# The first chunk of a fused attention block's projections: x on the sync engine's queue, products by tiles, identity products ahead

### What does this kernel compute?

```python
# x, ctx: (4, 1024, 512); 16 heads of 32
Q = heads(layernorm(x), Wq, bq); K = heads(ctx, Wk, bk); V = heads(ctx, Wv, bv)
scores = Q @ K.T / sqrt(32) + adj
scores = where(mask == 0, -inf, scores)
out = softmax(scores) @ V @ Wo.T + bo
x = x + tanh(g_xattn) * out
x = x + tanh(g_ffn) * ffn(layernorm(x))   # three coupling cycles on 512 features
```

### What was edited?

In the first chunk, the load of x moves from Pool's queue to the sync engine's, behind the two bias loads and a wait for the third context tile. The key products go tile by tile over all four accumulators instead of accumulator by accumulator. TensorE runs ten products of the identity with itself before them, into the bank of the transposes. VectorE normalizes x before it makes the low part of Wv, and the parts of Wq are made after those of the keys. Pool issues the second chunk's x and context before the first mask tile. The waits for x count anew.

```diff
--- before.py
+++ after.py
@@ -206,6 +206,7 @@
         b_loaded = sem("p_b_loaded")
         gate_loaded = sem("p_gate_loaded")
         x_loaded = sem("p_x_loaded")
+        first_x_loaded = sem("p_first_x_loaded")
         c_loaded = sem("p_c_loaded")
         c_tile_loaded = [sem(f"p_c_tile_loaded{t}") for t in range(ET)]
         wk_tile_loaded = [sem(f"p_wk_tile_loaded{t}") for t in range(ET)]
@@ -246,7 +247,6 @@
             make_identity(pool, ident, id_filled, id_ready)
             pool.memset(minus_half[:], -0.5).then_inc(id_filled, 1)
             pool.wait_ge(c_tile_loaded[ET - 2], 16)
-            pool.dma_start(x_raw[:], x[0:CH].rearrange("(t p) e -> p t e", p=P)).then_inc(x_loaded, 16)
             for n, array in ((1, WvT), (2, WqT)):
                 pool.dma_start(w_raw[n][:], array.rearrange("(t p) f -> p t f", p=P)).then_inc(w_loaded[n], 16)
             pool.wait_ge(id_filled, 2)
@@ -279,8 +279,6 @@
                 pool.dma_start(v_first[:], v_all[0:S, 0:P].rearrange("(t p) f -> p t f", p=P)).then_inc(first_loaded, 16)
 
             inverse_std(0)
-            pool.wait_ge(w_lo_ready, 2 * ET)
-            mask_tile(0)
             for c in range(1, NCH):
                 if c == 4:
                     first_group()
@@ -288,6 +286,9 @@
                 pool.dma_start(x_raw[:], x[ds(c * CH, CH), :].rearrange("(t p) e -> p t e", p=P)).then_inc(x_loaded, 16)
                 pool.wait_ge(c_lo_ready, ET * c)
                 pool.dma_start(c_raw[:], ctxT[ds(c, 1)].rearrange("a (t p) s -> p (a t) s", p=P)).then_inc(c_loaded, 16)
+                if c == 1:
+                    pool.wait_ge(w_lo_ready, 2 * ET)
+                    mask_tile(0)
                 inverse_std(c)
                 mask_tile(c)
 
@@ -300,6 +301,8 @@
             with nc.allow_non_contiguous_dma(reason="a bias of one element per partition"):
                 sp.dma_start(bias_q[:], bq.rearrange("(t p) -> p t", p=P)).then_inc(b_loaded, 16)
                 sp.dma_start(bias_k[:], bk.rearrange("(t p) -> p t", p=P)).then_inc(b_loaded, 16)
+                sp.wait_ge(c_tile_loaded[ET - 2], 16)
+                sp.dma_start(x_raw[:], x[0:CH].rearrange("(t p) e -> p t e", p=P)).then_inc(first_x_loaded, 16)
                 sp.dma_start(bv_rows[:], bv.partition_broadcast(P)).then_inc(b_loaded, 16)
                 sp.dma_start(small.gate_x[:], g_xattn.partition_broadcast(P)).then_inc(gate_loaded, 16)
                 sp.dma_start(small.gate_f[:], g_ffn.partition_broadcast(P)).then_inc(gate_loaded, 16)
@@ -334,14 +337,26 @@
                     last = three_pass(pe, acc[:, n % 4, :], lhs(0, t), lhs(1, t), rhs(0, t), rhs(1, t), t == 0, t == ET - 1)
                 return last
 
+            def first_keys():
+                pe.wait_ge(acc_read, 4)
+                for t in range(ET):
+                    pe.wait_ge(c_lo_ready, t + 1)
+                    pe.wait_ge(w_lo_ready, t + 1)
+                    for m in range(4):
+                        ms = slice(m * P, (m + 1) * P)
+                        last = three_pass(pe, acc[:, m, :], w_hi[:, 0, t, ms], w_lo[:, 0, t, ms], c_hi[:, t, :], c_lo[:, t, :], t == 0, t == ET - 1)
+                        if t == ET - 1:
+                            last.then_inc(acc_ready, 1)
+
             def chunk(c, first):
                 cs = (c_hi, c_lo)
                 xs = (xT_hi, xT_lo)
-                for m in range(4):
-                    w = lambda part, t: (w_hi, w_lo)[part][:, 0, t, m * P:(m + 1) * P]
-                    product(c, m, w, lambda part, t: cs[part][:, t, :]).then_inc(acc_ready, 1)
                 if first:
-                    pe.wait_ge(id_ready, 1)
+                    first_keys()
+                else:
+                    for m in range(4):
+                        w = lambda part, t: (w_hi, w_lo)[part][:, 0, t, m * P:(m + 1) * P]
+                        product(c, m, w, lambda part, t: cs[part][:, t, :]).then_inc(acc_ready, 1)
                 pe.wait_ge(xn_ready, c + 1)
                 for t in range(ET):
                     for s in range(TT):
@@ -360,6 +375,9 @@
                     w = lambda part, t: (w_hi, w_lo)[part][:, 2, t, m * P:(m + 1) * P]
                     product(c, 8 + m, w, lambda part, t: xs[part][:, t, :]).then_inc(acc_ready, 1)
 
+            pe.wait_ge(id_ready, 1)
+            for n in range(10):
+                pe.matmul(x_t[:, 0, 0:P], ident[:], ident[:], start=True, stop=True)
             chunk(0, True)
             with pe.Fori(1, NCH) as c:
                 chunk(c, False)
@@ -384,7 +402,6 @@
                 act.activation(w_hi[:, n], w_raw[n][:], ACT.Copy, scale=INV_SQRT_D if n == 2 else 1.0).then_inc(w_hi_ready, ET)
 
             split_weight(1)
-            split_weight(2)
             act.wait_ge(b_loaded, 48)
             act.wait_ge(bq_scaled, 1)
 
@@ -397,6 +414,8 @@
 
             def chunk(c, more):
                 high_parts(c, 0, bias_k)
+                if isinstance(c, int) and c == 0:
+                    split_weight(2)
                 for t in range(ET):
                     act.wait_ge(xT_ready, 4 * c + t + 1)
                     act.activation(xT_hi[:, t, :], x_t[:, t, :], ACT.Copy).then_inc(xT_hi_ready, 1)
@@ -417,7 +436,10 @@
             dve.sem_inc(acc_read, 4)
 
             def norm_stats(c):
-                dve.wait_ge(x_loaded, 16 * (c + 1))
+                if isinstance(c, int) and c == 0:
+                    dve.wait_ge(first_x_loaded, 16)
+                else:
+                    dve.wait_ge(x_loaded, 16 * c)
                 for s in range(TT):
                     last = dve.bn_stats(stats[:, s, :], x_raw[:, s, :])
                 last.then_inc(stats_ready, 1)
@@ -448,13 +470,12 @@
                 dve.tensor_tensor(c_lo[:, t, :], c_raw[:, t, :], c_hi[:, t, :].bitcast(F32), ALU.subtract).then_inc(c_lo_ready, 1)
                 dve.wait_ge(w_hi_ready, t + 1)
                 dve.tensor_tensor(w_lo[:, 0, t, :], w_raw[0][:, t, :], w_hi[:, 0, t, :].bitcast(F32), ALU.subtract).then_inc(w_lo_ready, 1)
+            norm_stats(0)
+            norm_apply(0)
             dve.wait_ge(b_loaded, 48)
             dve.tensor_scalar(bias_q[:], bias_q[:], INV_SQRT_D, None, ALU.mult).then_inc(bq_scaled, 1)
             dve.wait_ge(bq_scaled, 1)
-            norm_stats(0)
             split_weight(1)
-            norm_apply(0)
-            split_weight(2)
 
             def low_parts(c, n0, h0, bias):
                 for m in range(4):
@@ -465,9 +486,13 @@
 
             def chunk(c, more):
                 low_parts(c, 0, 0, bias_k)
+                if isinstance(c, int) and c == 0:
+                    split_weight(2)
                 for t in range(ET):
                     dve.wait_ge(xT_hi_ready, 4 * c + t + 1)
                     dve.tensor_tensor(xT_lo[:, t, :], x_t[:, t, :], xT_hi[:, t, :].bitcast(F32), ALU.subtract).then_inc(xT_lo_ready, 1)
+                if isinstance(c, int) and c == 0:
+                    dve.wait_ge(w_lo_ready, 3 * ET)
                 wait(dve, v_stored, 16 * c)
                 for m in range(4):
                     dve.wait_ge(acc_ready, NACC * c + 4 + m + 1)
```

### What does the profiler show before the change?

How to read it: one execution, slowest core, us unless ns; L and a number is a source line. 1 busy time by engine, 2 the same in 40 slices (tenths; PEclk the granted TensorE clock), 3 DMA queues, 4 the chain that set the end, 5 groups by cost and what they waited for, 6 DMA issues and landing times. The chain is left out here.

```text
span 1786.3 us, 33819 instructions
## 1 busy us (share of the span) xinstructions
PE 1755.9 (98%) x12328; PEld 1280.2 (72%) x12328; DVE 1436.3 (80%) x2518; ACT 1229.3 (69%) x2149; POOL 654.6 (37%) x591
## 2 busy tenths in 40 slices
PE   7999998999999999999999999999999999999997
PEld 6888887777777777777777777777784674774853
DVE  5544545999999999999999999999675966857848
ACT  3232224999999999999999999999754454445435
POOL 3342342323278552477432785542334020110100
PEclk9999999999999999999999999999999999999999
DMA  7678675766367654477753685644504441330101
GB/s 265 250 247 288 231 262 160 174 167 133 115 171 196 130 140 113 122 214 142 155 143 92 164 200 124 142 96 123 187 12 135 136 117 40 110 95 0 63 1 47
DMA packets 152212, 254.60 MB, mean 143 GB/s; under 512 B 17024, under 2 KB 69504, under 8 KB 152064
## 3 DMA queue, kind: packets, MB, share of 16 engines
q1 hardware_dynamic: 101408, 157.73, 27.4%
q0 software_dynamic: 50080, 93.87, 23.6%
q10 hardware_dynamic: 576, 1.05, 0.2%
HBM read 168.44 MB, written 84.15 MB: 141 GB/s over the span
## 5 line engine op out<-in xcount | busy, mean ns | idle before, releaser
L967 DVE CUSTOM_DVE_ANT_0 a_neg<-a_sc_ps,am 128x1024 f32<-128x1024 f32 x512 | 621.0, 1213 | 1.1 <-PE a_sc_ps L820 1.1
L916 ACT ACTIVATE a_prob<-a_neg,a_row_min 128x1024 f32<-128x1024 f32 x512 | 586.6, 1146 | 7.4 <-DVE a_row_min L967 4.3
L832 PEld LDWEIGHTS a_tr_ps<-ident,a_prob 128*128 128x128 f32 x4096 | 460.6, 140 | 136.1 <-issue 100.3
L832 PE MATMUL a_tr_ps<-ident,a_prob 128*128 128x128 f32 x4096 | 546.0, 276 | 1.4 <-ACT a_probT L896 1.4
L942 DVE COPY a_probT<-a_tr_ps 128x512 f32<-128x512 f32 x512 | 353.8, 691 | 49.0 <-PE a_tr_ps L832 36.5
L896 ACT ACTIVATE a_probT<-a_tr_ps 128x512 f32<-128x512 f32 x512 | 305.6, 597 | 74.2 <-PE a_tr_ps L832 49.0
L1299 PE MATMUL f_acc<-f_u,f_w 128*128 128x512 f32 x384 | 173.2, 595 | 0.0
L716 POOL DMA_DIRECT2D a_q_st<-q_parts x144 | 79.4, 557 | 210.8 <-PE a_sc_ps L820 175.5
L853 PE MATMUL a_o_ps<-a_probT,v_first 128*32 128x256 f32 x2048 | 137.0, 385 | 0.0
L853 PE MATMUL a_o_ps<-a_probT,a_v 128*32 128x256 f32 x2048 | 136.4, 385 | 0.2 <-ACT a_probT L896 0.2
L1299 PEld LDWEIGHTS f_acc<-f_u,f_w 128*128 128x128 f32 x384 | 71.7, 190 | 89.4 <-issue 76.8
(11 more groups left out here) (210 smaller groups left out, 2948.1 us busy)
## 6 DMA issues: line engine op xcount, KB each, us to landing
a_q_st<-q_parts POOLq DMA_DIRECT2D x144, 128.0 KB, 2.9
k_first<-k_parts POOLq DMA_DIRECT2D x24, 512.0 KB, 8.0
a_k_st<-k_parts POOLq DMA_DIRECT2D x24, 512.0 KB, 7.5
a_m_raw<-mask SPq DMA_DIRECT2D x24, 512.0 KB, 4.9
a_adj_raw<-adj SPq DMA_DIRECT2D x24, 512.0 KB, 5.9
p_x_raw<-x POOLq DMA_DIRECT2D x8, 1024.0 KB, 7.7
k_parts<-p_out_hi SPq DMA_DIRECT2D x32, 256.0 KB, 2.8
k_parts<-p_out_lo SPq DMA_DIRECT2D x32, 256.0 KB, 6.0
```

Source lines behind the costliest of these rows:

```text
L832: last = pe.transpose(tr_ps[:, half, j * P:(j + 1) * P], prob[:, r % NPROB, t * P:(t + 1) * P], ident[:])
L916: act.activation(prob[:, r % NPROB, :], neg[:, r % 2, :], ACT.Exp, scale=-1.0, bias=row_min[:, r % 2:r % 2 + 1], accum_out=row_sum[:, r // ...
L967: dve.tensor_tensor_reduce(out=neg[:, r % 2, :], in0=sc_ps[:, r % 2, :], in1=am[:, 2 * qb + qt, :], scale=-1.0, scalar=3.4e38, op0=ALU.add ...
```

### What were the times without the change?

| what | value |
|---|---|
| time, median of 3 (lowest to highest) | 1787.79 us (1784.71 to 1788.57) |
| the profiled execution's own time, its span | 1788.19 us, 1786.3 us |
| mean granted TensorE clock of the span | 0.992 |
| busy: TensorE, VectorE, ScalarE, Pool | 98%, 80%, 69%, 37% of the span |
| TensorE's waits from 0 to 250 us | 7.0 us for the first low part of Wk, 3.7 for xn, 0.5 for an accumulator |
| issue to landing of x, Wv, Wq (Pool's queue) | 7.8, 9.6, 11.4 us |
| issue to landing of bias_q, bias_k, bv (sync queue) | 6.2, 6.1, 8.0 us |

### Faster or slower?

The kernel needs nearly the same time, 0.3% less.

The kernel after takes 1781.16 us (median of 7, 1778.71 to 1783.62); the kernel before takes 1787.79 us (7 runs, 1784.71 to 1790.43). The ratio is 0.997 with a 95% interval of [0.9958, 0.9982]: faster, by 0.18 to 0.42%, or 3.2 to 7.5 us. The forecast was 1785.8 us with a range from 1782.6 to 1788.8. The profiled execution after took 1780.7 us with a span of 1778.9 us, 7.4 us less than that of before.

The account below looks back on a forecast made before the run. TensorE was taken to set the time, through its restart in the first chunk. 1787.8 - 1.4 (net gain at the transposes) - 0.25 x 2.3 (clock) gave about 1785.8 us, between 1782.6 and 1788.8.

Parts of the forecast that it names:

- Where TensorE's start is set: First chunk: TensorE, busy 98%, runs without a gap from 27.93 us; moving that restart forward passes to the end one for one.
- The normalization first: First chunk on VectorE: normalizing ahead of Wv's low part brings it 2.4 us earlier for the same arrival of x.
- The arrival of x: x on the sync queue, behind bias loads' small elements and sharing bandwidth with Wv and Wq, lands at 16.7, 1 us later.
- The clock: Restart at granted clock near 0.51; if the gap stays short and clock high, some 2 us more (0.25 x 2.3 counted).
- The identity products and the keys by tiles: First keys at full clock end nearer 18 than 21 us, but transposes wait for xn, so only idle time lengthens.
- What was pushed back has slack: First chunk: Wq's parts, bias and first mask tile, moved later, have several us of slack behind the value products.
- Pool's loads "only keep up": Second chunk: Pool's earlier loads only keep up with the later chunks, which are bound by TensorE and shift along.

### Why was the prediction wrong?

**The main cause.** TensorE's restart in the first chunk, from where on it works practically without a gap, comes 5.9 us earlier (value products at 22.05 us instead of 27.93). Two things carry it in series: x reaches VectorE 3.3 us earlier (12.36 instead of 15.64), because its bulk starts to move over 2 us sooner on the sync engine's queue than on Pool's, and VectorE normalizes it before it makes Wv's low part. With x back on Pool's queue alone the kernel takes 1784.28 us, with VectorE's old order alone 1784.80 us, with both new 1781.16 us. Two further parts are needed to keep the gain: with Wq's parts made ahead of those of the first keys, as before, the kernel takes 1784.81 us, and with Pool's old order for the second chunk's loads 1789.68 us. No kernel had x's new queue and the new order of the normalization alone.

**Where TensorE's start is set: right.** The prediction said that only the time of the restart counts, since TensorE has no gap after it, and that it passes to the end one for one. The values were 5.9 us earlier, attention's first scores 5.9 us earlier (289.40 against 295.33), the medians differ by 6.6 us, and the ratio puts the gain between 3.2 and 7.5 us.

**The normalization first: right in mechanism and size.** The prediction gave it 2.4 us at the transposes. In the kernel after xn (the normalized x) starts 0.04 us after rstd (its scale, which Pool computes) is ready (16.80 against 15.72 + 1.04), and the 2.5 us that VectorE spent between the two before are gone. Once x is early the order is worth more than that: with Wv's low part in front again, VectorE has to wait for Wv's high part until 19.08, and the transposes start 4.5 us later (23.25 against 18.77).

**The arrival of x: wrong, and the step that failed.** The prediction let x land at 16.7 us, 1 us later than before, because it would lie behind small elements that hold all queues until 11.7 us and would then share the bandwidth with Wv and Wq. It landed at 12.36, 3.3 us earlier than before. Together with the 2.5 us of the order on VectorE this makes up the 5.9 us by which the transposes start earlier. With the arrival as measured the same sum gives 1787.8 - 2.5 - 3.3 = 1782.0 us without a clock term.

Two readings were behind the miss. The small elements ahead of x are those of the two bias loads, and in the kernel before these had landed by 9.4 us (issued at 2.59 and 3.29, 6.2 and 6.1 us to landing); what came later was of bv and the gates, which the change puts behind x. And the low rate in the kernel before, 51 to 76 GB/s from 9.1 to 11.05 us, was for the most part no crowd. x was already issued (from 7.72 to 8.66), but its queue had moved 0.04 MB by 11 us: bulk data on Pool's queue begins only between 11 and 12 us, over 2 us behind the end of the issue, and for some 0.6 us from 9.4 on nothing moves at all. The same load on the sync queue, issued at 7.10, had moved for the greater part by 11 us (that queue moved 0.76 MB from 8.5 on, of which bv can be 0.26 MB at most). Wv's data on Pool's queue began only after 12 us, so there was hardly any sharing either.

With x issued from Pool at 7.07 in the kernel after, it landed at 15.06, while many slices of the DMA view showed 0 GB/s and only 82 small packets were in the stretch instead of 508. And in the kernel with Pool's old order a load of 1 MB issued from Pool at 33.83, with no small element beside it, had moved 0.10 MB by 36.5 us. This excludes the small elements as the cause. What Pool's queue does in the time between the issue and the bulk stays open.

The Trainium skill says in "DMA: Bandwidth & Descriptors", section "Latency and other measured facts", that the first byte comes after about 0.6 us on the hardware path and about 1 us on the software path. The direction agrees with these traces. On Pool's queue the first packets are counted 1.3 to 1.8 us behind the start of x's issue in the kernel before (2 packets from 9.0 to 9.5 us), but x's landing is set by the bulk, which began more than 3 us behind that start.

**The clock: priced in the wrong case, and too high.** The prediction expected a long gap, hence a granted clock near 0.51 at the restart, and gave a short gap at full clock one chance in four with 2.3 us. With x early and normalized first the gaps were 0.92 and 1.32 us, the granted clock stayed at 1.00 (2.4 GHz), and the 16 transposes took 1.97 us instead of 3.65. Where a variant left gaps of 3.84, 5.63 and 3.46 us, the transposes or products behind them ran at the low level (3.67 and 3.38 us of transposes, a first product of 0.77 us). So the clock came along with the shorter gap, and the two terms should not have been treated as independent. What the transposes save does not bring the values forward, as these now wait for the first accumulator: from the first transpose to the first value product it takes 3.28 us after and 3.30 us before. What shows is what the value products save: the last value tile is read 6.8 us earlier where the first product starts 5.9 us earlier, so some 0.9 us in this pair of traces.

**The identity products and the keys by tiles: right that they do not help, for half the reason.** They do end the keys near 18 us instead of 21, as predicted. With both undone the kernel takes 1781.29 us, the same: the keys then end near 20.3, the transposes follow at once, and the values still have to wait 0.77 us for the first accumulator's read. That they let the keys run at full clock is seen in the products (0.39 us instead of 0.63) and not in the granted clock, which reads 1.00 from 7 to 13 us in the kernels before and after alike.

**What was pushed back has slack: right for Wq's parts, but their old place was overlooked.** The prediction followed the value products to the transposes only. They also wait until the first key accumulator has been read, at 22.05 us, and with Wq's parts still ahead of that read they start at 24.65. In the kernel before this was hidden behind the late transposes. Without this part the change would have lost 2.6 us of its early start; the time shows 3.6 us by the medians and 1.3 us by the ratios, and the two intervals overlap.

**Pool's loads "only keep up": right, but without a price.** Alone on the kernel before they change nothing that shows (1787.14 us, ratio 1.0 [0.9989, 1.0012]). Without them an early first chunk stores its values in the middle of the second chunk's loads, TensorE waits 8.34 us for accumulators that are read behind the late context, and the kernel takes 1789.68 us instead of 1781.16.

### What carries over to other kernels?

When a load is late, look at what its queue moved between issue and landing. If the queue moved next to nothing while the engines stood empty for part of the time, the bandwidth was not the limit, and another queue can bring the load forward, as it did here by 3 us. Check too which of the loads ahead had already landed. When one stage is brought forward, bring the next stage's loads forward as well, and look for the next wait behind the one that is removed (here the first accumulator's read); leaving out such a supporting edit can cost more than the whole gain. And an idle time that is shortened can keep the clock high, so price the gap and the clock as one case.

### What did the runs show of the hardware?

- One load of 1 MB, issued at 7.07 us from Pool and at 7.10 from the sync engine, was there 8.0 and 5.3 us later. The issue itself takes 0.95 us on Pool and 0.37 us on the sync queue. Later loads of 1 MB from Pool, issued at 33.49 and 33.83 us in two kernels, reached the full rate only between 36.5 and 38 us. For a software DMA the Trainium skill ("DMA: Bandwidth & Descriptors", section "Anatomy of one DMA — SWDGE (gpsimd) path") gives a fit of 2.0 us plus bytes / 436e3, an estimate of 4.4 us for this load. The 8.0 us measured here, with only small and 256 KB loads beside it at first, are clearly above it, and so are 5.8 us for the load issued at 33.49.
- TensorE's granted clock stayed at 1.00 over idle times of 0.9 to 1.3 us and stood near 0.5 after idle times of 3.46, 3.67, 3.84, 5.63 and 8.34 us. After the identity products ran from 1.52 to 5.4 us, the keys from 6.72 on took 0.47 us for the first and then 0.39, where before they took some 0.63 us each until about 12.8. The granted clock reads 1.00 there in both kernels, so in the first microseconds of a kernel it did not tell how fast the products ran. That the faster keys bring nothing here is due to the waits that follow.
- A load that leaves at about the same time can take longer because of a store: the second chunk's context, issued at 34.33 and 34.67 us in two kernels, was there at 42.03 with the value store behind it (7.6 us) and at 45.10 with the store beside it (10.4 us). From 34.5 to 42 us all queues together moved 2.16 and 2.06 MB, and the store's queue took 0.57 MB of the latter.
